# Windowed attention: sums from a column of ones, q and k normalised on GpSimd, maxima subtracted before 512-wide exponentials

## Chip, core and metric

The kernel runs on one core of one Trainium2 chip. The metric is the device time of one execution in microseconds (us). The engines are TensorE (PE; its weight loads are shown apart as PEld), VectorE (DVE), ScalarE (ACT), GpSimd (POOL) and SyncE (SP). They run side by side and meet at semaphores.

## What is computed

A two-layer decoder over 64 sequences of 128 tokens, 128 channels. The change touches only the local attention, which runs twice (`window0`, `window1`), once for each layer of the last block:

```python
def _layer(x, wqkv, qs, ksc, wo, lg, lb, w1, b1, w2, b2):
    h = shift_token(x)                       # second half of the channels, one token later
    q, k, v = jnp.split(h @ wqkv, 3, axis=-1)    # 8 heads of 64
    ...
    q = l2norm(q) * qs
    k = l2norm(k) * ksc
    q, k = rotary_xpos(q, k)
    o = local_attention(q, k, v)             # softmax over a masked window of keys
    x = x + o @ wo
    ...
```

## The kernel before

The program is a chain of phases. `phase_window` is the local attention; each of its five engine blocks is written by hand, and each engine runs its own list in that order. A step works on one sequence (128 tokens on the 128 partitions); there are 64, in 16 groups of four. Step s of the loop handles several sequences at once, each at its own stage: projections of sequence s-1, scores of s-2, exponentials of s-3, attention times V of s-4, and so on. After the last group `DRAIN` (7) more steps empty the pipeline. An engine's list has the same items in every step; what an engine waits for is written as `wait_ge` on counting semaphores.

One step, by engine, with the lines of the profile:

- PE: transposes of rotated q and k into pT (L2290), products K, V and Q from the transposed input `xs` (L2299, L2300, L2308), the mask as a bf16 product into the scores pS (L2315), scores of q times k (L2318; `kTm` holds k twice with one head's half zeroed, so that two heads share a product of 256 columns), transposes of the probabilities P (L2328), the transpose of the input (L2336), V times P for each head (L2345; 64 weight columns, heads in turn on the left and right half of the array), and the output projection (L2357).
- DVE: normalises k (L2463), adds the residual (L2473, which ends a sequence), sums P by head and inverts the sums (L2452, L2456), multiplies q and k by the rotary tables into A and B (L2440, L2443), sums the squares (L2448), clamps them (L2481), takes the row maxima of the scores (L2487) and multiplies them by q's inverse norm into `bias` (L2489).
- ACT: eight exponentials of 128 columns with per-head bias and scale (L2381), squares (L2371), and copies from PSUM (qT L2390, kTm L2394, oT L2402, V L2406, PT L2411, xs L2417 and L2418), then ln and exp for the inverse norms (L2423, L2425).
- POOL: multiplies P by the inverse sums (L2257), adds A and B (L2265), stores (L2269).

PSUM tiles are pQ, pK, pV, two pT, two pS and pO, a bank each.

## Time and profile before

| what | us |
|---|---|
| median of 3 runs | 3722.03 (3720.81 to 3723.74) |
| profiled execution, its own time | 3730.87 |
| its span (first to last instruction) | 3729.1 |
| first and last store of window0's sequences, R (L2473) in steady steps | 2137.8 and 2609.3 |
| PE busy in the span | 3083.3 |
| DVE busy | 2761.7 |
| ACT busy | 2539.7 |
| POOL busy | 1309.0 |

The two window phases take roughly 2030 to 2700 us and 2876 to 3545 us of the span; all else is the same program in both kernels. A busy time says how much of a stretch an engine was occupied; what sets a step's length is read from the order of the instructions inside one step and from who waits for whom.

### The profile page before, as it was taken

To read this page: it belongs to the slowest core of one execution; us is meant where nothing else is said; L and a number is where in the kernel's file an instruction comes from. 1 tells how busy PE (TensorE), PEld (TensorE's weight loads), DVE (VectorE), ACT (ScalarE), POOL (GpSimd) and SP (SyncE) were. 2 spreads that over 40 slices of the span, in tenths; PEclk is the share of its full clock that TensorE was granted. 3 is DMA by queue.
4 is the path that set the end of the run, shared out by engine and by line. 5 is a ranking of instruction groups with operands and counts; after the bars stand their busy time and mean duration, and the time that the engine had idled before them with its cause. 6 is when DMAs were issued, how large, how long until landed. Compare 5 with 4: busy or idle time off the path is not lost. (4 is left out here: it accounts for less than half of the span.)

```text
span 3729.1 us, 79673 instructions
## 1 busy us (share of the span) xinstructions
PE 3083.3 (83%) x23892; PEld 2192.5 (59%) x23892; DVE 2761.7 (74%) x7214; ACT 2539.7 (68%) x5664; POOL 1309.0 (35%) x1671
## 2 busy tenths in 40 slices
PE   6759998777997387888886888888898898888888
PEld 3326777456887265666554566666654566666654
DVE  6866666754665766888787888888754888888766
ACT  6647776544665245777675888888754788888855
POOL 0011121574444112333333444444421444444433
PEclk8869998898999698999998999999999999999999
DMA  4123333332222644555422000000011000000021
...
DMA packets 170819, 276.48 MB, mean 74 GB/s; under 512 B 26042, under 2 KB 100964, under 8 KB 169956
## 3 DMA queue, kind: packets, MB, share of 16 engines
...
## 5 line engine op out<-in xcount | busy, mean ns | idle before, releaser
L2257 POOL TENSOR_TENSOR window_P<-window_P,window_rec 128x512 f32<-128x512 f32 x256 | 265.7, 1038 | 573.3 <-DVE window_rec L2456 573.3
L2381 ACT ACTIVATE window_P<-window_pS,window_bias,window_rn 128x128 f32<-128x128 f32 x1024 | 371.7, 468 | 5.7 <-DVE window_bias L2489 2.8
L2265 POOL TENSOR_TENSOR window_rot<-window_A,window_B 128x512 f32<-128x512 f32 x256 | 326.0, 1273 | 133.4 <-DVE window_B L2443 133.4
L2318 PE MATMUL window_pS<-window_kTm,window_qT 128*128 128x256 f32 x1024 | 268.5, 385 | 0.0
L2452 DVE TENSOR_REDUCE window_total<-window_P 128x4 f32<-128x512 f32 x256 | 175.5, 686 | 108.8 <-ACT window_P L2381 108.8
L2411 ACT ACTIVATE window_PT<-window_pT 128x512 f32<-128x512 f32 x256 | 139.1, 596 | 171.5 <-PE window_pT L2328 171.5
L1750 DVE SCALAR_TENSOR_TENSOR moe_Hf<-moe_pU,moe_act_g 128x512 f32<-128x512 f32 x208 | 143.4, 689 | 141.0 <-PE moe_pU L1496 86.4
L1607 ACT ACTIVATE moe_act_g<-moe_pG 128x512 f32<-128x512 f32 x208 | 125.8, 605 | 153.0 <-PE moe_pG L1496 107.5
L2318 PEld LDWEIGHTS window_pS<-window_kTm,window_qT 128*128 128x128 f32 x1024 | 199.6, 195 | 36.9 <-issue 1.1
L1428 POOL DMA_INDIRECT expert_rows<-moe_y,moe_xt x144 | 150.4, 1044 | 169.4 <-ACT moe_y L1562 130.4
L809 DVE TENSOR_REDUCE cross_top<-cross_pS 128x4 f32<-128x308 f32 x256 | 121.6, 477 | 118.4 <-PE cross_pS L623 111.1
L2315 PE MATMUL window_pS<-window_maskb,window_identb 128*128 128x512 bf16 x256 | 99.6, 389 | 115.4 <-ACT window_kTm L2394 115.3
L984 POOL TENSOR_TENSOR cross_shifted<-cross_shifted,cross_top 128x308 f32<-128x308 f32 x128 | 89.0, 695 | 281.3 <-DVE cross_top L1198 281.3
L1048 PE MATMUL cross_pT<-cross_ident,cross_P 128*77 128x128 f32 x1024 | 160.0, 279 | 30.7 <-ACT cross_P L1153 28.6
L2487 DVE TENSOR_REDUCE window_neg_max<-window_pS 128x4 f32<-128x512 f32 x256 | 174.3, 681 | 5.9 <-PE window_pS L2318 5.9
L750 ACT ACTIVATE cross_P<-cross_pE 77x512 f32<-77x512 f32 x256 | 147.1, 592 | 45.3 <-PE cross_pE L641 42.0
L1159 ACT ACTIVATE cross_PT<-cross_pT 77x512 f32<-77x512 f32 x256 | 150.4, 587 | 38.1 <-PE cross_pT L1048 36.7
L2448 DVE TENSOR_REDUCE window_ss<-window_sq 128x8 f32<-128x512 f32 x256 | 173.2, 677 | 0.0
L1153 ACT ACTIVATE cross_P<-cross_shifted 128x308 f32<-128x308 f32 x256 | 117.8, 460 | 76.9 <-POOL cross_shifted L984 46.3
L2290 PEld LDWEIGHTS window_pT<-window_ident,window_rot 128*128 128x128 f32 x1024 | 124.5, 142 | 76.9 <-issue 66.2
L2345 PE MATMUL window_pO<-window_PT,window_V 128*64 128x128 f32 x2048 | 140.2, 277 | 32.4 <-ACT window_PT L2411 32.2
L2290 PE MATMUL window_pT<-window_ident,window_rot 128*128 128x128 f32 x1024 | 154.8, 274 | 6.8 <-POOL window_rot L2265 6.8
...
## 6 DMA issues: line engine op xcount, KB each, us to landing
...
```

The costliest lines, as they stand in the source:

```text
L750: nc.scalar.activation(P[q][:, :], pE[q % 2][0:S2, :], ACT.Exp).then_inc(exp_done, 1)
L1048: last = nc.tensor.transpose(pT[t % 2][0:S2, r * S:(r + 1) * S], P[t][:, r, :], ident[:, :])
L1159: nc.scalar.activation(PT[q][:, :], pT[q % 2][0:S2, :], ACT.Copy).then_inc(pt_copied, 1)
L1428: pool.indirect_dma_start(returned, bass.IndirectOffsetOnAxis(ap=xt[m % 4][:, j, D:D + 1].bitcast(U32), axis=0), y[m % 2][:, j, :], None). ...
L2257: nc.gpsimd.tensor_tensor(P[i][:, h, :], P[i][:, h, :], rec[:, h].unsqueeze(2).to_broadcast([S, 4, S]), ALU.mult).then_inc(p_normed, 1)
L2265: nc.gpsimd.tensor_tensor(rot[j][i][:, :, :], A[j][:, :, :], Bm[j][:, :, :], ALU.add).then_inc(rot_done, 1)
L2290: last = nc.tensor.transpose(pT[j][:, c, :], rot[j][i][:, 2 * c:2 * c + 2, :].rearrange("p h d -> p (h d)"), ident[:, :])
L2318: last = nc.tensor.matmul(pS[j][:, 2 * c:2 * c + 2, :], qT[:, 2 * j + c, :], kTm[:, 2 * j + c, :, :], start=False, stop=(c == 1), skip_gro ...
L2381: nc.scalar.activation(P[i][:, h, :], pS[h // 4][:, h % 4, :], ACT.Exp, bias=bias[:, h:h + 1], scale=rn[i][:, h:h + 1]).then_inc(exp_done, 1)
L2448: nc.vector.reduce_sum(ss[:, WH * j:WH * j + WH], sq[j][:, :, :], AX.X).then_inc(ss_done, 1)
L2452: nc.vector.reduce_sum(total[:, 4 * j:4 * j + 4], P[i][:, 4 * j:4 * j + 4, :], AX.X).then_inc(total_done, 1)
L2487: nc.vector.tensor_reduce(neg_max[:, h], pS[j][:, :, :], AX.X, ALU.max, negate=True).then_inc(max_done, 1)
```

## The change

It rewrites `phase_window`:

- V gets a 65th column of ones for each head, so that P times V gives the softmax sum too. The product is turned round: the transposed P is the stationary operand (128 columns), V the moving one (65 columns). The results lie in the first 260 columns of pO (even heads) and of pV (odd heads). DVE inverts the sums and scales the results there into `on`, which PE transposes back through pT[0] for the output projection.
- DVE subtracts the row maximum from the scores (512 wide) into P, and ACT takes two exponentials of 512 columns in place. The sums and the scaling of P by POOL go.
- POOL normalises both q and k; q is no longer scaled in the exponential.
- The scores use each head's 64 partitions as rows of the array (qT[r], kT[r], r = 0:64 or 64:128), heads in turn, 16 instructions of 128 columns in place of 8 of 256; kTm's halves go.
- The input transpose becomes two products of 64 weight columns (ident and a shifted ident), into columns 260 to 387 of pO; xs and oT get two buffers.
- DVE's three table multiplications become one of 1024 columns, its two sums of squares one, and the clamp a maximum over pairs.
- `DRAIN` is 8.

```diff
...
+        xs = [sb(f"xs{i}", [D, S]) for i in range(2)]
+        sq, ss, floor = sb("sq", [S, 2 * WH, WD]), sb("ss", [S, 2 * WH, 2]), sb("floor", [S, 2 * WH])
...
+        AB = [sb(f"AB{j}", [S, 2, WH, WD]) for j in range(2)]
...
+        V = [sb(f"V{b}", [S, WH, HEAD_COLS]) for b in range(GB)]
...
+        pQ, pK, pV, pO = (ps(n, [S, 512]) for n in ("pQ", "pK", "pV", "pO"))
         pT = [ps(f"pT{i}", [128, 4, S]) for i in range(2)]
-        pS = [ps(f"pS{i}", [S, 4, S]) for i in range(2)]
-        pO = ps("pO", [128, PAIRS, S])
+        pS = [ps(f"pS{j}", [S, PAIRS, S]) for j in range(2)]
+        outs = [p[:, 0:PAIRS * HEAD_COLS].rearrange("p (c d) -> p c d", d=HEAD_COLS) for p in (pO, pV)]
+        pX = pO[:, X_AT:X_AT + S]
...
+            def normalise(n, i, at, j):
+                pool.wait_ge(rn_done, n + 1)
+                pool.wait_ge(rot_added, n * 4 + 2 * at + 2)
+                nc.gpsimd.tensor_tensor(rot[j][i][:, :, :], rot[j][i][:, :, :],
+                                        rn[i][:, WH * j:WH * j + WH].unsqueeze(2).to_broadcast([S, WH, WD]), ALU.mult).then_inc(normed, 1)
+
+            def add(n, i, at, j):
+                pool.wait_ge(ab_done, n * 2 + at + 1)
+                if seq(n - 2):
+                    pool.wait_ge(t_ready, (n - 2) * 2 + at + 1)
+                for to, fr in ((h0, h1), (h1, h0)):
+                    nc.gpsimd.tensor_tensor(rot[j][i][:, :, to], AB[j][:, 0, :, to], AB[j][:, 1, :, fr], ALU.add).then_inc(rot_added, 1)
+
...
+                if seq(s - 2):
+                    normalise(s - 2, b % 2, 0, 1)
+                    normalise(s - 2, b % 2, 1, 0)
                 if seq(s - 1):
...
+                    add(s - 1, (b - 1) % 2, 0, 1)
+                    add(s - 1, (b - 1) % 2, 1, 0)
+                if b == 3 and there(g - 2):
...
+                    for j in (1, 0):
+                        pe.wait_ge(exp_done, n * EXPS + (1 if j else EXPS))
...
+                        for c in range(PAIRS):
+                            last = nc.tensor.transpose(pT[j][:, c, :], P[i][:, j, c, :], ident[:, :])
+                        last.then_inc(pt_ready, 1)
...
-                    nc.tensor.transpose(pV[:, 0:S], x[u][:, b, :], ident[:, :]).then_inc(xt_ready, 1)
+                        pe.wait_ge(xs_copied, s)
+                    if seq(s - 5):
+                        pe.wait_ge(on_done, (s - 5) * 2 + 1)
+                    nc.tensor.matmul(pX[0:64, :], x[u][:, b, 0:64], ident[:, :], start=True, stop=True)
+                    nc.tensor.matmul(pX[64:128, :], x[u][:, b, 64:128], shift[:, :], start=True, stop=True).then_inc(xt_ready, 1)
+                if seq(s - 1):
+                    n, i = s - 1, (b - 1) % 2
+                    pe.wait_ge(xs_copied, n + 1)
+                    if seq(n - 1):
+                        pe.wait_ge(ab_done, (n - 1) * 2 + 1)
+                    nc.tensor.matmul(pK[:, :], xs[i][:, :], wqkv[:, INNER:2 * INNER], start=True, stop=True).then_inc(k_ready, 1)
+                    if seq(s - 5):
+                        pe.wait_ge(on_done, (s - 5) * 2 + 2)
+                    elif seq(n - 1):
+                        pe.wait_ge(v_copied, n)
+                    nc.tensor.matmul(pV[:, :], xs[i][:, :], wqkv[:, 2 * INNER:3 * INNER], start=True, stop=True).then_inc(v_ready, 1)
+                if seq(s - 2):
+                    n, i = s - 2, b % 2
...
+                    if seq(s - 4):
+                        pe.wait_ge(pt_copied, (s - 4) * 2 + 1)
...
+                    for c in range(PAIRS):
+                        last = nc.tensor.transpose(pT[1][:, c, :], rot[1][i][:, 2 * c:2 * c + 2, :].rearrange("p h d -> p (h d)"),
+                                                   ident[:, :])
+                    last.then_inc(t_ready, 1)
+                if seq(s - 1):
+                    n, i = s - 1, (b - 1) % 2
+                    if seq(s - 7):
...
+                    nc.tensor.matmul(pQ[:, :], xs[i][:, :], wqkv[:, 0:INNER], start=True, stop=True).then_inc(q_ready, 1)
...
+                    pe.wait_ge(normed, n * 2 + 2)
...
+                    for c in range(PAIRS):
+                        last = nc.tensor.transpose(pT[0][:, c, :], rot[0][i][:, 2 * c:2 * c + 2, :].rearrange("p h d -> p (h d)"),
+                                                   ident[:, :])
+                    last.then_inc(t_ready, 1)
...
+                    for j in range(2):
+                        nc.tensor.matmul(pS[j][:, :, :], identb[:, :], maskb[:, :].unsqueeze(1).to_broadcast([S, PAIRS, S]),
+                                         start=True, stop=False, skip_group_check=True)
                 if seq(s - 4):
...
+                    for at, j in enumerate((1, 0)):
+                        pe.wait_ge(pt_copied, n * 2 + at + 1)
+                        if seq(n - 1):
+                            pe.wait_ge(on_done, (n - 1) * 2 + j + 1)
+                        if j == 0 and seq(s):
+                            pe.wait_ge(xs_copied, s + 1)
+                        if j == 1 and seq(s - 1):
+                            pe.wait_ge(v_copied, s)
+                        for c in range(PAIRS):
+                            last = nc.tensor.matmul(outs[j][:, c, :], PT[:, j, c, :], V[b][:, 2 * c + j, :], start=True, stop=True)
+                        last.then_inc(pv_ready, 1)
+                if seq(s - 2):
+                    n = s - 2
+                    pe.wait_ge(t_copied, n * 2 + 2)
+                    for c in range(PAIRS):
+                        for j in range(2):
+                            r = slice(64 * j, 64 * j + 64)
+                            last = nc.tensor.matmul(pS[j][:, c, :], qT[r, c, :], kT[r, c, :], start=False, stop=(c == PAIRS - 1),
+                                                    skip_group_check=True)
+                            if c == PAIRS - 1:
+                                last.then_inc(s_ready, 1)
...
+                    pe.wait_ge(on_done, n * 2 + 2)
...
+                    for c in range(PAIRS):
+                        last = nc.tensor.transpose(pT[0][:, c, :], on[:, c, :, :].rearrange("p j d -> p (j d)"), ident[:, :])
+                    last.then_inc(ot_ready, 1)
...
+                        last = nc.tensor.matmul(pQ[:, 0:D], oT[b % 2][:, c, :], wo[:, c, :], start=(c == 0), stop=(c == PAIRS - 1))
...
-                    for h in range(WH):
-                        if h % 4 == 0:
-                            act.wait_ge(bias_done, n * 2 + h // 4 + 1)
-                        nc.scalar.activation(P[i][:, h, :], pS[h // 4][:, h % 4, :], ACT.Exp, bias=bias[:, h:h + 1],
-                                             scale=rn[i][:, h:h + 1]).then_inc(exp_done, 1)
+                    for at, j in enumerate((1, 0)):
+                        act.wait_ge(sub_done, n * 2 + at + 1)
+                        nc.scalar.activation(P[i][:, j, :, :], P[i][:, j, :, :], ACT.Exp).then_inc(exp_done, 1)
...
+                    n = s - 4
+                    for at, j in enumerate((1, 0)):
+                        act.wait_ge(pt_ready, n * 2 + at + 1)
+                        if seq(n - 1):
+                            act.wait_ge(pv_ready, (n - 1) * 2 + at + 1)
+                        nc.scalar.activation(PT[:, j, :, :], pT[j][:, :, :], ACT.Copy).then_inc(pt_copied, 1)
+                if seq(s):
+                    act.wait_ge(xt_ready, s + 1)
+                    if seq(s - 2):
+                        act.wait_ge(q_ready, s - 1)
+                    nc.scalar.activation(xs[b % 2][:, :], pX, ACT.Copy).then_inc(xs_copied, 1)
...
+                    nc.scalar.activation(V[(b - 1) % GB][:, :, 0:WD], pV[:, :].rearrange("p (h d) -> p h d", d=WD), ACT.Copy).then_inc(v_copied, 1)
...
+                    nc.scalar.activation(kT[:, :, :], pT[1][:, :, :], ACT.Copy).then_inc(t_copied, 1)
...
+                    nc.scalar.activation(oT[(b - 1) % 2][:, :, :], pT[0][:, :, :], ACT.Copy).then_inc(ot_copied, 1)
...
-                of4 = of[:, :].rearrange("p (h d) -> p h d", d=WD)
-                nc.vector.tensor_tensor(A[j][:, :, :], of4, tables[:, 2 * j, :].unsqueeze(1).to_broadcast([S, WH, WD]),
-                                        ALU.mult).then_inc(ab_done, 1)
...
+                nc.vector.tensor_tensor(AB[j][:, :, :, :], of[:, :].rearrange("p (h d) -> p h d", d=WD).unsqueeze(1).to_broadcast([S, 2, WH, WD]),
+                                        tables[:, 2 * j:2 * j + 2, :].unsqueeze(2).to_broadcast([S, 2, WH, WD]), ALU.mult).then_inc(ab_done, 1)
 
...
+                if seq(s - 5):
+                    n = s - 5
+                    dve.wait_ge(pv_ready, n * 2 + 2)
+                    for j in range(2):
+                        nc.vector.reciprocal(rec[:, j, :], outs[j][:, :, WD]).then_inc(rec_done, 1)
+                        dve.wait_ge(rec_done, n * 2 + j + 1)
+                        if seq(n - 1):
+                            dve.wait_ge(ot_ready, n)
+                        nc.vector.tensor_tensor(on[:, :, j, :], outs[j][:, :, 0:WD], rec[:, j, :].unsqueeze(2).to_broadcast([S, PAIRS, WD]),
+                                                ALU.mult).then_inc(on_done, 1)
+                if seq(s - 7):
...
+                    nc.vector.tensor_tensor(R[w][:, at, :], pQ[:, 0:D], xr[w][:, at, :], ALU.add).then_inc(summed, 1)
+                if seq(s - 1):
+                    n = s - 1
+                    rotate(n, 0, 1, pK)
+                    rotate(n, 1, 0, pQ)
+                    if seq(n - 1):
+                        dve.wait_ge(ss_max, n)
+                    nc.vector.reduce_sum(ss[:, :, 0], sq[:, :, :], AX.X).then_inc(ss_done, 1)
+                    dve.wait_ge(ss_done, n + 1)
+                    if seq(n - 1):
+                        dve.wait_ge(ln_done, n)
+                    nc.vector.tensor_reduce(floor[:, :], ss[:, :, :], AX.X, ALU.max).then_inc(ss_max, 1)
...
+                    for at, j in enumerate((1, 0)):
                         dve.wait_ge(s_ready, n * 2 + j + 1)
-                        nc.vector.tensor_reduce(neg_max[:, h], pS[j][:, :, :], AX.X, ALU.max, negate=True).then_inc(max_done, 1)
-                        dve.wait_ge(max_done, n * 2 + j + 1)
-                        nc.vector.tensor_tensor(bias[:, h], neg_max[:, h], rn[i][:, h], ALU.mult).then_inc(bias_done, 1)
+                        nc.vector.tensor_reduce(neg_max[:, j, :], pS[j][:, :, :], AX.X, ALU.max, negate=True).then_inc(max_done, 1)
+                        dve.wait_ge(max_done, n * 2 + at + 1)
+                        if seq(n - 2):
+                            dve.wait_ge(pt_ready, (n - 1) * 2)
+                        nc.vector.tensor_tensor(P[i][:, j, :, :], pS[j][:, :, :], neg_max[:, j, :].unsqueeze(2).to_broadcast([S, PAIRS, S]),
+                                                ALU.add).then_inc(sub_done, 1)
             ph.leave(dve, "dve")
 
 
@@ -2709,7 +2746,7 @@
```

PE, a steady step of window0 before, from k's transposes to the output projection (pT, pS: PSUM; the digit is the buffer):

```order
L2290 MATMUL window0_pT1<-window0_ident,window0_rot11 128x128 x4
L2308 MATMUL window0_pQ<-window0_wqkv,window0_xs 128x512
L2315 MATMUL window0_pS0<-window0_maskb,window0_identb 128x512
L2318 MATMUL window0_pS0<-window0_kTm,window0_qT 128x256 x2
L2315 MATMUL window0_pS1<-window0_maskb,window0_identb 128x512
L2318 MATMUL window0_pS1<-window0_kTm,window0_qT 128x256 x2
L2328 MATMUL window0_pT0<-window0_ident,window0_P1 128x128 x4
L2328 MATMUL window0_pT1<-window0_ident,window0_P1 128x128 x4
L2336 MATMUL window0_pV<-window0_ident,window0_x0 128x128
L2345 MATMUL window0_pO<-window0_PT,window0_V1 64x128 x8
L2357 MATMUL window0_pQ<-window0_wo,window0_oT 128x128 x4
```

PE after, from the transposes of P to the scores:

```order
L2293 MATMUL window_pT<-window_ident,window_P 128x128 x8
L2302 MATMUL window_pO<-window_ident,window_x 64x128
L2303 MATMUL window_pO<-window_shift,window_x 64x128
L2309 MATMUL window_pK<-window_wqkv,window_xs 128x512
L2314 MATMUL window_pV<-window_wqkv,window_xs 128x512
L2323 MATMUL window_pT<-window_ident,window_rot 128x128 x4
L2332 MATMUL window_pQ<-window_wqkv,window_xs 128x512
L2341 MATMUL window_pT<-window_ident,window_rot 128x128 x4
L2349 MATMUL window_pS<-window_maskb,window_identb 128x512 x2
L2362 MATMUL window_pV<-window_V,window_PT 128x65 x4
L2362 MATMUL window_pO<-window_V,window_PT 128x65 x4
L2370 MATMUL window_pS<-window_kT,window_qT 128x128 x8
```

The scores moved behind P times V, and P times V became 128 wide with 65 columns. The input transpose (L2302) now stands ahead of K, V and Q and behind the transposes of P.

DVE, a steady step of window0 before, from the table products to k's normalisation:

```order
L2440 TENSOR_TENSOR window0_A1<-window0_pK,window0_tables 128x512
L2443 TENSOR_TENSOR window0_B1<-window0_pK,window0_tables 128x8x32 x2
L2448 TENSOR_REDUCE window0_ss<-window0_sq1 128x8
L2440 TENSOR_TENSOR window0_A0<-window0_pQ,window0_tables 128x512
L2443 TENSOR_TENSOR window0_B0<-window0_pQ,window0_tables 128x8x32 x2
L2448 TENSOR_REDUCE window0_ss<-window0_sq0 128x8
L2481 TENSOR_SCALAR window0_ss<-window0_ss 128x16
L2487 TENSOR_REDUCE window0_neg_max<-window0_pS0 128x4
L2489 TENSOR_TENSOR window0_bias<-window0_neg_max,window0_rn0 128x4
L2487 TENSOR_REDUCE window0_neg_max<-window0_pS1 128x4
L2489 TENSOR_TENSOR window0_bias<-window0_neg_max,window0_rn0 128x4
L2463 TENSOR_TENSOR window0_rot11<-window0_rot11,window0_rn1 128x512
```

DVE after, from the last scaled result over the table products and maxima to the next:

```order
L2483 TENSOR_TENSOR window0_AB1<-window0_pK,window0_tables 128x1024
L2483 TENSOR_TENSOR window0_AB0<-window0_pQ,window0_tables 128x1024
L2512 TENSOR_REDUCE window0_ss<-window0_sq 128x16
L2516 TENSOR_REDUCE window0_floor<-window0_ss 128x16
L2521 TENSOR_REDUCE window0_neg_max<-window0_pS1 128x4
L2525 TENSOR_TENSOR window0_P0<-window0_pS1,window0_neg_max 128x512
L2521 TENSOR_REDUCE window0_neg_max<-window0_pS0 128x4
L2525 TENSOR_TENSOR window0_P0<-window0_pS0,window0_neg_max 128x512
L2491 RECIPROCAL window0_rec<-window0_pO 128x4
L2495 TENSOR_TENSOR window0_on<-window0_pO,window0_rec 128x4x64
L2491 RECIPROCAL window0_rec<-window0_pV 128x4
L2495 TENSOR_TENSOR window0_on<-window0_pV,window0_rec 128x4x64
```

The maxima and two subtractions now come directly ahead of the inversions and of `on`, the scaled results of an older sequence; in front of them stand the table products.

## Rows read from the trace of the kernel before

**Rows 1.** The page, part 1: busy time of each engine over the span.
```profile
PE 3083.3 (83%) x23892; PEld 2192.5 (59%) x23892; DVE 2761.7 (74%) x7214; ACT 2539.7 (68%) x5664; POOL 1309.0 (35%) x1671
```

**Rows 2.** Windows: stretch, length, busy us of PE, PEld, DVE, ACT, POOL, clock, DMA.
```profile
2130.00:2610.00 480.00, 428.31 (x2735) 303.88 (x2733) 417.54 (x911) 407.79 (x1006) 227.84 (x204) 1.00 0.06 20
3000.00:3480.00 480.00, 428.13 (x2731) 303.27 (x2729) 416.96 (x911) 407.65 (x1007) 227.01 (x204) 1.00 0.06 20
```

**Rows 3.** Line 2473, 2130 to 2610: count, min/median/max ns, first and last start.
```profile
L2473 DVE TENSOR_TENSOR window_R<-window_pQ,window_xr x48: 282/292/292, 2137.8 to 2609.3; 128x128 f32<-128x128 f32 x48
```

**Rows 4.** Timeline of DVE: start us, us, engine, line, operation, [idle before, releaser].
```profile
2410.36 0.69 DVE L2452 TENSOR_REDUCE window_total<-window_P 128x4 f32<-128x512 f32 x1 [0.50 <-ACT window_P L2381]
2411.08 0.18 DVE L2456 RECIPROCAL window_rec<-window_total 128x4 f32<-128x4 f32 x1
2411.18 0.69 DVE L2440 TENSOR_TENSOR window_A<-window_pK,window_tables 128x512 f32<-128x512 f32 x1
2411.78 0.75 DVE L2443 TENSOR_TENSOR window_B<-window_pK,window_tables 128x256 f32<-128x256 f32 x2
...
2415.01 0.77 DVE L2481 TENSOR_SCALAR window_ss<-window_ss 128x16 f32<-128x16 f32 x1
2415.69 0.68 DVE L2487 TENSOR_REDUCE window_neg_max<-window_pS 128x4 f32<-128x512 f32 x1
2416.40 0.16 DVE L2489 TENSOR_TENSOR window_bias<-window_neg_max,window_rn 128x4 f32<-128x4 f32 x1
```

**Rows 5.** Timeline of ACT in the same stretch.
```profile
2407.42 2.90 ACT L2381 ACTIVATE window_P<-window_pS,window_bias,window_rn 128x128 f32<-128x128 f32 x8
2410.18 0.64 ACT L2371 ACTIVATE window_sq<-window_pK 128x512 f32<-128x512 f32 x1
2410.65 0.64 ACT L2390 ACTIVATE window_qT<-window_pT 128x512 f32<-128x512 f32 x1
...
2415.30 1.08 ACT L2411 ACTIVATE window_PT<-window_pT 128x512 f32<-128x512 f32 x2 [1.33 <-PE window_pT L2328]
```

**Rows 6.** Timeline of PE in the same stretch (f32 products are two instructions each).
```profile
2408.48 1.02 PE L2299 MATMUL window_pK<-window_wqkv,window_xs 128*128 128x512 f32 x2
...
2410.20 0.60 PE L2290 MATMUL window_pT<-window_ident,window_rot 128*128 128x128 f32 x4
...
2412.49 0.39 PE L2315 MATMUL window_pS<-window_maskb,window_identb 128*128 128x512 bf16 x1 [0.83 <-ACT window_kTm L2394]
2412.72 1.03 PE L2318 MATMUL window_pS<-window_kTm,window_qT 128*128 128x256 f32 x4
...
2414.66 1.04 PE L2328 MATMUL window_pT<-window_ident,window_P 128*128 128x128 f32 x8
...
2416.04 1.09 PE L2345 MATMUL window_pO<-window_PT,window_V 128*64 128x128 f32 x16 [0.23 <-ACT window_PT L2411]
```

**Rows 7.** Timeline of PE's weight loads (PEld), 2416 to 2418.
```profile
2416.01 0.88 PEld L2345 LDWEIGHTS window_pO<-window_PT,window_V 128*64 128x64 f32 x16 [0.44 <-issue]
2417.06 0.97 PEld L2357 LDWEIGHTS window_pQ<-window_wo,window_oT 128*128 128x128 f32 x8 [0.17 <-issue]
2417.95 0.14 PEld L2290 LDWEIGHTS window_pT<-window_ident,window_rot 128*128 128x128 f32 x1
```

**Rows 8.** Timeline of POOL in the same stretch.
```profile
2411.34 1.04 POOL L2257 TENSOR_TENSOR window_P<-window_P,window_rec 128x512 f32<-128x512 f32 x1 [0.36 <-DVE window_rec L2456]
...
2414.46 1.28 POOL L2265 TENSOR_TENSOR window_rot<-window_A,window_B 128x512 f32<-128x512 f32 x1 [0.50 <-DVE window_B L2443]
```

**Rows 9.** Timeline of PEld in an earlier phase, products 8 columns wide.
```profile
651.49 1.83 PEld L1457 LDWEIGHTS moe_pO<-moe_wg,moe_xTf 128*128 128x128 f32 x8
```

**Rows 10.** Line 1457, whole span: ns min/median/max of one.
```profile
L1457 PEld LDWEIGHTS moe_pO<-moe_wg,moe_xTf x64: 333/333/337, 631.9 to 665.3; 128*128 128x128 f32 x64
```

**Rows 11.** Windows, 651.49 to 654: the clock stands after the five busy times.
```profile
651.49:654.00 2.51, 2.51 (x14) 2.51 (x14) 1.85 (x15) 1.08 (x2) 0.00 (x0) 0.50 0.00 0
```

295 lines of the change are left out of this document (103 added, 192 removed).

## The prediction

> **What bounds the kernel now.** I read the page's busy times first: PE 83%, DVE 74%, ACT 68%, POOL 35% of the span [rows 1]. No engine is full, so the windows come next. In steady stretches of the two phases the clock is 1.00 and, for 48 steps in 480 us, a step holds 8.9 us of PE, 8.7 of DVE, 8.5 of ACT and 4.7 of POOL [rows 2]. A step lasts (2609.3 - 2137.8) / 47 = 10.03 us [rows 3]. So what sets it is a round trip, seen in the timelines: ACT's eight exponentials take 2.90 us [rows 5], DVE waits 0.50 for the second half of them, sums and inverts, and goes without a gap through tables, squares, clamp and maxima to the bias [rows 4], which releases the next exponentials. PE waits 0.83 and 0.23 us in it [rows 6], ACT 1.33 [rows 5].
>
> **What the change removes.** Two sums of 0.69, a clamp of 0.77, two bias products of 0.16, k's scaling (0.69, as L2440) leave DVE [rows 4]. It gains two subtractions (512 from PSUM, like L2440), two scalings of 256 and wider tables. Spacing of 512-wide operations is 0.60 us (2411.18 to 2411.78), of 256-wide 0.33 (two in 0.75, the last lasting 0.42), so 0.27 for 256 elements more: 1024 elements take 1.14 us of the engine and last 1.23 [rows 4]. Sum for a step: scalings and inversions 2 x (0.21 + 0.33), residual 0.25, tables 2 x 1.14, squares 1.26, pair maximum 0.1 to 0.2, maxima and subtractions 2 x (0.71 + 0.60): 7.8 us, about a us less than now. ACT: ten 512-wide operations at 0.48 to 0.52 [rows 5] and three small ones, 5.8 us for 8.5. POOL: two scalings at 1.04 and two additions at 1.28 [rows 8], 4.7, as now. By these three alone the step would shrink. PE's work grows, and the round trip is another one.
>
> **PE's terms.** A transpose costs 0.11 (eight in 1.04, of which the last lasts 0.27, so 0.16 pass after its last column), a 512-wide f32 product 0.86 (two instructions, 0.43 apart), the mask 0.22 [rows 6].
> - P times V. Now 16 instructions from 2416.04 to 2417.13 [rows 6]; less the tail 0.93 us, heads side by side in halves of the array. After, each has 128 weight columns and only 65 moving ones, and no halves. The nearest row is a product of 8 columns with 128 x 128 f32 weights: eight loads in 1.83, the last 0.33, so 1.50 / 7 = 0.214 us each, however few columns follow [rows 9, 10], at clock 0.50 [rows 11]. That is 1.2 GHz; at 2.4 it is 0.107, near the 0.11 of the output projection (eight loads from 2417.06 to 2417.95) [rows 7]. 16 x 0.107 = 1.7 us; the ends are 0.9 (today's spacing) and 1.8. I take 1.7, from the row whose load also outlasts the product.
> - Scores. Now 8 x 0.215 = 1.7 (four in 1.03) [rows 6]. After, 16 of half as many columns on row halves in turn: 0.86 if the halves overlap, 1.7 if not. No row has row halves; column halves do overlap in L2345, so I take 0.86.
> - Change of array shape. The last column of L2345 is through at 2417.13 - 0.16 = 2416.97; the next load starts at 2417.06 and needs 0.107: 0.20 us lost [rows 6, 7]. Before there is one such place behind P times V and one ahead of it that lies in a wait. After, the input transpose and the scores are both split: two changes (0.4 us) stand on PE's path.
> - The transposes of `on` add 0.44, the input transpose 0.15.
> PE's own sum: transposes 0.87 + 0.87 + 0.44, input 0.27, K, V, Q 2.58, mask 0.43, P times V 1.7, scores 0.86, output 0.89, changes of shape 0.8: 9.7 us against about 8.7 by the same terms now.
>
> On overlap the Trainium skill (TensorE: Matmul & The Clock Gate, Part 3) has matmuls of different row groups run concurrently. No run here shows it; by it the scores are 0.86, without it 1.7.
>
> **The new round trip.** PE's input transpose of step s writes beside the even heads' sums in pO, so it waits for the first scaling `on` of s-5. On DVE that stands behind the maxima and subtractions of s-3, which wait for the scores that PE ends late in step s-1. K, V, Q, P times V and the next scores all stand behind the input transpose. So once a step this chain closes:
> 1. DVE: maximum 0.68 + 0.03, subtraction 0.60, again both, inversion 0.18 + 0.03, scaling 0.42 [rows 4]: 3.25.
> 2. To PE 0.11 (PT's first half ends at 2415.90, the load starts at 2416.01) [rows 5, 7], input transpose 0.27, change of shape 0.20: 0.58.
> 3. K to k's transposes. They wait for PT's odd half to leave pT[1], and ACT copies it behind the square of K: K 0.86 + 0.16 + 0.04, square 0.48, copy 0.60, to PE 0.11, load 0.11: 2.36, of which K and V cover 1.72 and the rest is a new stall of 0.6.
> 4. k's transposes 0.43, Q 0.86, q's 0.43, mask 0.43: 2.15.
> 5. P times V 1.7.
> 6. Change of shape 0.20, scores 0.86, tail and signal 0.20: 1.26.
> Sum 11.3 us. While DVE runs part 1, PE has only `on`'s transposes, the output projection and P's transposes (2.2) and then stands for about a us. POOL's normalising ends some 3 us ahead of its use, the exponentials a whole step: both are hidden, and if POOL took 2 us longer nothing would move.
>
> A second chain is close: parts 1 and 2, 3, then k's transposes and Q with tail (1.5), Q's square 0.63, table 1.14, squares 1.26, pair maximum 0.1: 10.9 us. It decides if P times V is cheaper than I say. The clamp L2481 took 0.77 us for 16 elements and ended 0.03 behind POOL's addition (2414.46 + 1.28) [rows 4, 8]; its replacement I price at 0.1 to 0.2, since it looks like a wait for POOL and not like work; if the 0.77 were the operation's own, this chain would be 11.5 and the two would be level.
>
> The Trainium skill (SBUF - State Buffer) has GpSimd and certain DVE operations exclude each other on a shared port for a whole instruction; the row agrees. By it the new maximum over pairs, a reduction, costs its own 0.1 to 0.2; without it 0.77.
>
> **The sum.** The step goes from 10.03 to 11.3, +1.27. Of 64 steps in a phase the chain closes in some 56: it needs five sequences in flight, and at the end K, V and Q are gone and the drain's steps are short, which about pays for the one step more. 1.27 x 112 = +142 us. The profiled execution took 3730.9, 8.9 above the median 3722.0, so 3873 there and 3864 as a median. Set-up changes by a us or two (POOL's two casts no longer stand ahead of the first product).
>
> **The rivals.**
> - A, the chain as summed: 3864, with 3825 to 3900 for errors of 0.3 us in a step. For it: every term but one has a row.
> - B, row halves do not overlap: the scores cost 0.86 more, the step is 12.0 to 12.2, 3725 + 112 x 2.05 = about 3950. For it: nothing in the trace shows row halves at work. Against: column halves overlap.
> - C, P times V is near 1.0 or the stall of part 3 is absent, and the second chain or what is left of the first decides: 10.6 to 10.9, 3786 to 3820. For it: the price is carried over from another clock. Against: loads of this shape never come closer than 0.107 here.
> - D, the other side: the round trip hides. If DVE's scaling reached PE before PE has ended its 2.2 us of other work, that is if parts 1 and 3 together were 1.6 us shorter (two maxima and two subtractions at half their price), PE's own sum 9.7 would set the step: 3722 - 0.33 x 112 = 3685. For it: all three other engines are relieved, and PE idles in today's step 1.1 us too. Against: reads of 512 from PSUM take 0.68 in every row.
> - E, gains and losses cancel: near 3722, only by an accident of D and C.
> The lists do what the words say; a change without effect is not to be had.
>
> **How the numbers follow.** A 0.58, B 0.12, C 0.16, D 0.09, E 0.03, beyond B 0.02. The forecast is A's 3864. The range from 3775 to 3960 takes in A, B and C, 0.86 of the cases, since their bounds touch. A measurement of this kernel tells 0.2% (7.4 us) from no change; faster by more than that: D 0.09; within it 0.03; slower: A, B, C and beyond, 0.88.
>
> **What the profile after would show.** PE's input transpose waits 1 us for `on` in every step, and k's transposes 0.6 for ACT's PT: the chain. P times V: 16 instructions in 1.7 us, else C. Scores: the pS0 and pS1 instructions in pairs in 0.86 us, else B. ACT idles over 4 us in a step and DVE over 3. A clamp of 0.2 us. If instead PE runs without a gap, it is D. What would make the sum wrong altogether is a clock below 1.00 in the steady stretch, as PE streams fewer columns than now; the gaps of today's step do not lower it [rows 2].

## The result, and the profile after

The changed kernel takes 3886.53 us (median of 4 runs, 3884.84 to 3890.79), the kernel before, on the same chip, 3722.89 (3720.81 to 3724.29). The ratio is 1.0439, 95% interval 1.0425 to 1.0453: slower by 163.6 us, where 142 were forecast. The profiled execution took 3885.84.

The page's busy times come first (as [rows 1]), then the windows (as [rows 2]: stretch, length, busy us of PE, PEld, DVE, ACT, POOL, clock, DMA), then the residual's line in the same stretch (as [rows 3]) and over each of the two phases.

```profile
PE 3194.0 (82%) x25812; PEld 2331.6 (60%) x25812; DVE 2624.9 (68%) x6460; ACT 2217.7 (57%) x4640; POOL 1335.7 (34%) x1919
```
```profile
2130.00:2610.00 480.00, 411.83 (x2991) 305.64 (x2989) 318.75 (x543) 251.09 (x543) 208.38 (x262) 1.00 0.05 17
3000.00:3480.00 480.00, 412.90 (x3016) 308.02 (x3016) 319.81 (x541) 250.96 (x544) 207.91 (x261) 1.00 0.05 17
```
```profile
L2505 DVE TENSOR_TENSOR window_R<-window_pQ,window_xr x42: 278/280/282, 2131.8 to 2603.8; 128x128 f32<-128x128 f32 x42
L2505 DVE TENSOR_TENSOR window_R<-window_pQ,window_xr x64: 278/280/292, 2085.7 to 2771.9; 128x128 f32<-128x128 f32 x64
L2505 DVE TENSOR_TENSOR window_R<-window_pQ,window_xr x64: 278/280/292, 3009.4 to 3698.4; 128x128 f32<-128x128 f32 x64
```

A step takes (2603.8 - 2131.8) / 41 = 11.51 us, for 10.03. The clock stays at 1.00. In the 480 us DVE is busy 98.8 us less than before and ACT 156.7 us less, in part because only 42 steps begin in place of 48. A step holds 318.75 / 480 x 11.51 = 7.6 us of DVE for 8.7 and 6.0 of ACT for 8.5, so both stand still for a larger part of a longer step. PE has 9.9 us in a step, and no engine is full.

The chain of waits over one step (start, us, what; a piece runs to its own end; "issue" is time that nothing in the profile explains, mostly an operation that overlaps the next, or a signal under way) shows where the step closes:

```profile
2401.40 0.84 PE window_pV L2362 x8
2402.24 0.89 PE window_pO L2362 x8
2403.14 1.14 PE window_pS L2370 x16
...
2404.30 0.70 DVE window_neg_max L2521
...
2405.63 0.69 DVE window_neg_max L2521
...
2406.96 0.18 DVE window_rec L2491
...
2407.16 0.43 DVE window_on L2495
...
2407.73 0.29 PE window_pO L2302
...
2408.17 1.07 PE window_pK L2309 x2
...
2409.82 0.60 ACT window_PT L2426
2410.42 0.14 issue
2410.56 0.63 PE window_pT L2323 x4
...
```

It goes from the scores through maxima, subtractions and the first scaling to the input transpose, K, ACT's copy of PT and back over PE's list. These are the forecast's six parts, in its order. The waits of the same kernel, 2200 to 2600 (engine, line waited for: us in total, times, longest), name the two places at which PE stands:

```profile
PE window_pO L2302 <- DVE window_on L2495: 40.6, 35, 1.3
PE window_pT L2323 <- ACT window_PT L2426: 16.4, 35, 0.5
```

1.16 us and 0.47 us a step, the second with its own cause on ACT. The timelines of PE, ACT and DVE in this step give the terms (start, us, engine, line, operation, [idle before, releaser]):

```profile
2401.24 1.00 PE L2362 MATMUL window_pV<-window_V,window_PT 128*128 128x65 f32 x8
2402.08 1.06 PE L2362 MATMUL window_pO<-window_V,window_PT 128*128 128x65 f32 x8
2403.07 1.16 PE L2370 MATMUL window_pS<-window_kT,window_qT 64*128 64x128 f32 x16
...
2407.73 0.29 PE L2302 MATMUL window_pO<-window_ident,window_x 128*64 128x128 f32 x1 [1.15 <-DVE window_on L2495]
...
2409.07 1.02 PE L2314 MATMUL window_pV<-window_wqkv,window_xs 128*128 128x512 f32 x2
2410.56 0.63 PE L2323 MATMUL window_pT<-window_ident,window_rot 128*128 128x128 f32 x4 [0.47 <-ACT window_PT L2426]
2411.02 0.60 PE L2332 MATMUL window_pQ<-window_wqkv,window_xs 128*128 128x512 f32 x1
```
```profile
2407.07 0.63 ACT L2417 ACTIVATE window_P<-window_P 128x512 f32<-128x512 f32 x1 [0.63 <-DVE window_P L2525]
2409.32 0.60 ACT L2408 ACTIVATE window_sq<-window_pK 128x512 f32<-128x512 f32 x1 [1.62 <-PE window_pK L2309]
2409.82 1.08 ACT L2426 ACTIVATE window_PT<-window_pT 128x512 f32<-128x512 f32 x2
```
```profile
2403.59 0.19 DVE L2516 TENSOR_REDUCE window_floor<-window_ss 128x16 f32<-128x32 f32 x1
2404.30 0.69 DVE L2521 TENSOR_REDUCE window_neg_max<-window_pS 128x4 f32<-128x512 f32 x1 [0.53 <-PE window_pS L2370]
```

As in the forecast, 0.16 us pass after a group's last column. P times V runs from 2401.24 to 2402.08 + 1.06 - 0.16 = 2402.98, so 1.74 us. K's first column is at 2409.07 - 0.86 = 2408.21, k's transposes' at 2411.02 - 0.43 = 2410.59. So the parts are:

| part | forecast | measured |
|---|---|---|
| 1 maxima, subtractions, first scaling | 3.25 | 3.28 (2404.30 to 2407.58) |
| 2 input transpose, to K's first column | 0.58 | 0.63 (to 2408.21) |
| 3 K to k's transposes | 2.36 | 2.38 (to 2410.59) |
| 4 k's transposes, Q, q's, mask | 2.15 | 2.16 |
| 5 P times V | 1.7 | 1.74 |
| 6 scores, to the first maximum | 1.26 | 1.32 (2402.98 to 2404.30) |
| step | 11.3 | 11.51 |

### The profile page after: what moved, and what is told of

It is laid out like the page before. It is cut to its first block, busy times and chain, and to the rows that moved or that the text cites. A ratio compares the mean times of both kernels' runs of the same rounds, so it can differ in the third digit from the quotient of the medians.

```text
span 3884.3 us, 83067 instructions
## 1 busy us (share of the span) xinstructions
PE 3194.0 (82%) x25812; PEld 2331.6 (60%) x25812; DVE 2624.9 (68%) x6460; ACT 2217.7 (57%) x4640; POOL 1335.7 (34%) x1919
## 4 chain that ended last, share of the span: by engine, by line
PE 30%; DVE 9%; issue 8%; ACT 2%; POOL 1%; ACTq 0%; DVEq 0%; DMA 0%; POOLq 0%; SPq 0%
DVE window_neg_max L2521 5%; PE window_pS L2370 4%; PE window_pK L2309 3%; PE window_pO L2362 3%; PE window_pQ L2332 3%; PE window_pV L2362 3%; PE geglu_pO L2643 2%; PE geglu_pG L2631 2%; PE geglu_pA L2635 2%; PE window_pT L2323 2%; ACT window_PT L2426 2%; PE window_pT L2341 1%; PE window_pS L2349 1%; DVE window_on L2495 1%; PE window_pO L2302 1%
## 5 line engine op out<-in xcount | busy, mean ns | idle before, releaser
L2258 POOL TENSOR_TENSOR window_rot<-window_AB 128x256 f32<-128x256 f32 x512 | 360.8, 726 | 579.4 <-DVE window_AB L2483 420.5
L2250 POOL TENSOR_TENSOR window_rot<-window_rot,window_rn 128x512 f32<-128x512 f32 x256 | 261.1, 1040 | 241.8 <-ACT window_rn L2462 241.8
L2454 ACT ACTIVATE window_oT<-window_pT 128x512 f32<-128x512 f32 x128 | 76.4, 597 | 403.4 <-PE window_pT L2384 403.4
L2483 DVE TENSOR_TENSOR window_AB<-window_pK,window_tables 128x1024 f32<-128x1024 f32 x128 | 156.7, 1224 | 208.1 <-ACT window_sq L2408 208.1
L2483 DVE TENSOR_TENSOR window_AB<-window_pQ,window_tables 128x1024 f32<-128x1024 f32 x128 | 156.7, 1225 | 196.6 <-ACT window_sq L2408 162.9
L2417 ACT ACTIVATE window_P<-window_P 128x512 f32<-128x512 f32 x256 | 161.3, 630 | 87.5 <-DVE window_P L2525 85.4
L2408 ACT ACTIVATE window_sq<-window_pK 128x512 f32<-128x512 f32 x128 | 76.3, 596 | 196.5 <-PE window_pK L2309 196.5
L2525 DVE TENSOR_TENSOR window_P<-window_pS,window_neg_max 128x512 f32<-128x512 f32 x256 | 177.0, 692 | 11.3
L2302 PE MATMUL window_pO<-window_ident,window_x 128*64 128x128 f32 x256 | 53.5, 291 | 155.4 <-DVE window_on L2495 139.8
L1048 PEld LDWEIGHTS cross_pT<-cross_ident,cross_P 128*77 128x77 f32 x1024 | 121.7, 148 | 60.0 <-issue 37.2
L2323 PEld LDWEIGHTS window_pT<-window_ident,window_rot 128*128 128x128 f32 x512 | 54.7, 142 | 168.5 <-issue 156.1
L2512 DVE TENSOR_REDUCE window_ss<-window_sq 128x16 f32<-128x1024 f32 x128 | 154.7, 1209 | 0.0
```

Of the source, the lines that this page charges most:

```text
L1048: last = nc.tensor.transpose(pT[t % 2][0:S2, r * S:(r + 1) * S], P[t][:, r, :], ident[:, :])
L2250: nc.gpsimd.tensor_tensor(rot[j][i][:, :, :], rot[j][i][:, :, :], rn[i][:, WH * j:WH * j + WH].unsqueeze(2).to_broadcast([S, WH, WD]), ALU ...
L2258: nc.gpsimd.tensor_tensor(rot[j][i][:, :, to], AB[j][:, 0, :, to], AB[j][:, 1, :, fr], ALU.add).then_inc(rot_added, 1)
L2417: nc.scalar.activation(P[i][:, j, :, :], P[i][:, j, :, :], ACT.Exp).then_inc(exp_done, 1)
L2483: nc.vector.tensor_tensor(AB[j][:, :, :, :], of[:, :].rearrange("p (h d) -> p h d", d=WD).unsqueeze(1).to_broadcast([S, 2, WH, WD]), table ...
L2512: nc.vector.reduce_sum(ss[:, :, 0], sq[:, :, :], AX.X).then_inc(ss_done, 1)
```

## The experiments

All start from the changed kernel and change one thing, unless it is said otherwise. Times are medians; the kernel before ran beside them, with medians of 3723.3 to 3725.6, up to 2.7 us above its 3722.9 in the result, so a difference from 3886.53 is known to some 3 us. "Step" is the residual's line as above.

**K ahead of the input transpose.** The chain should open where K waits for `on` without needing it.

```diff
+                    nc.tensor.matmul(pK[:, :], xs[i][:, :], wqkv[:, INNER:2 * INNER], start=True, stop=True).then_inc(k_ready, 1)
...
                     nc.tensor.matmul(pX[0:64, :], x[u][:, b, 0:64], ident[:, :], start=True, stop=True)
...
-                    nc.tensor.matmul(pK[:, :], xs[i][:, :], wqkv[:, INNER:2 * INNER], start=True, stop=True).then_inc(k_ready, 1)
```

> Edit: on PE the product K moves ahead of the input transpose, so it no longer stands behind the wait for `on`. Theory (a chain that closes once per step sets it, DVE's scaling to input transpose to K to rotations to scores to maxima): K needs only the copy xs, which was made a step before, so part 2 of the chain (.63 us with its semaphore) and the stall of .47 us in front of k's transposes leave it, and the scaling's .63 of part 1 too. The chain then falls under PE's own work and PE waits little: step 10.0 to 10.2 us instead of 11.51, 112 steps, 3886 - 150 to 170 = 3715 to 3740 us, near the kernel before. Wait of the input transpose (window_pO, L2302) under .3 us a step. Rival (PE's longer work, P times V and the changes of array shape, sets the step): 11.4 to 11.5, 3870 to 3886 us, and the wait only moves to another instruction of PE.

3717.32 us (ratio to before 0.998, 0.997 to 0.9989), step 10.10: one product moved gives back 169 us, the whole loss and a little more. The rival is out. But the text expected too much of one thing: the scaling and the input transpose did not leave the chain. In its chain of waits V, behind the input transpose, is where it closes now:

```profile
2407.61 0.44 DVE window_on L2497
...
2408.18 0.29 PE window_pO L2308
...
2408.63 1.13 PE window_pV L2316 x2
```

What left is K (its columns are 0.86) and the stall of 0.47 behind it, together most of the 1.41 us a step.

**The scaling a step earlier, on DVE**, behind the clamp and ahead of the maxima; it was first in DVE's list.

```diff
-        rec, on = sb("rec", [S, 2, PAIRS]), sb("on", [S, PAIRS, 2, WD])
+        rec, on = sb("rec", [S, 2, PAIRS]), [sb(f"on{i}", [S, PAIRS, 2, WD]) for i in range(2)]
...
-                if seq(s - 5):
-                    n = s - 5
+                if seq(s - 4):
+                    n, i = s - 4, b % 2
                     dve.wait_ge(pv_ready, n * 2 + 2)
```

> Edit: DVE inverts and scales the attention output in the step in which PE made it, behind the clamp and ahead of the maxima, into one of two `on` buffers, instead of after the maxima of that step. Theory (closed chain): inversion and scaling (.21 + .42, the second pair outside the chain as before) leave part 1, and the input transpose finds `on` done; the chain that is left runs from the subtraction's end through the exponentials and the transposes of P. Step about 10.2 us, 3886 - 1.3 x 112 = 3740 us, range 3715 to 3775. Wait of the input transpose under .3 us. Rival (PE's own work sets the step): 3870 to 3886 us. Second rival (the inversion now waits for P times V in the same step and holds DVE back, so the maxima start later): part of the gain is lost, 3780 to 3850 us, with DVE waiting at the inversion for PE.

3747.59 us (1.0058, 1.0039 to 1.0076), step 10.33. The input transpose no longer appears among the waits. The chain that is left passes both scalings, the maxima, the second exponential, K's square, the copy of PT, k's transposes, Q, Q's square, its table product and the sums of squares. DVE has no wait at the inversion: the second rival fell. So the two scalings did not leave the chain that sets the step; they now stand in one that ends like the forecast's second chain, with Q's square, table and squares.

**The score products with halves apart.** Part 6 rests on their overlap.

```diff
-                    for c in range(PAIRS):
-                        for j in range(2):
+                    for j in range(2):
+                        for c in range(PAIRS):
                             r = slice(64 * j, 64 * j + 64)
```

> Edit: the 16 score products are issued as eight of rows 0 to 63 and then eight of rows 64 to 127, instead of in turn. Nothing else changes, and DVE's first maximum waits for all 16 either way. Theory (products on different row halves run beside each other): they took 1.16 us in turn, and take .107 each one behind another = 1.7 us apart; the scores stand in the chain, so the step grows by .5 to .6 us, 112 x .55 = 62, 3935 to 3955 us. Rival (they don't overlap at all and 1.16 us is what 16 short products take): no change, 3880 to 3895 us.

3948.93 us: +62.4, step (2607.9 - 2139.2) / 39 = 12.02. In its chain of waits the scores are 0.51 longer than above, and the step is 0.51 longer:

```profile
2410.19 1.65 PE window_pS L2370 x16
```

So products on the two row halves do run side by side, in part, and all of the scores stand in the chain. The Trainium skill (TensorE: Matmul & The Clock Gate, Part 3: Packing small matmuls) has row groups run concurrently; by 1.14 against 1.65 this case agrees, with a third saved, not half.

**PT copied ahead of K's square on ACT.**

```diff
-                if seq(s - 1):
-                    square(s - 1, 0, 1, pK, k_ready)
                 if seq(s - 4):
...
                         nc.scalar.activation(PT[:, j, :, :], pT[j][:, :, :], ACT.Copy).then_inc(pt_copied, 1)
+                if seq(s - 1):
+                    square(s - 1, 0, 1, pK, k_ready)
```

> Edit: ACT copies the transposed P ahead of the square of K, instead of behind it. Theory (part 3 of the chain holds a stall of k's transposes behind that copy, .47 us): the stall goes, and the step is 11.51 - .47 = 11.04, or less if the square of K, which then follows the copies at once, doesn't delay the rotation; 10.6 to 11.05 us, 3785 to 3835 us. Wait of k's transposes (window_pT, L2323) for the copy of PT under .1 us. Rival (the stall is cover for the wait for POOL's rotation, which ends there anyway): step 11.4 to 11.5, 3875 to 3890 us, and L2323 waits for POOL instead. Second rival (the square of K now comes later and takes the rotation's table product with it): slower than 3890 us.

3806.18 us (1.0217, 1.02 to 1.0234), step 10.85, 0.66 less. The wait of L2323 is gone, and so is the detour in part 3: V runs from 2401.59 to 2402.45 in the chain, and k's transposes follow without a gap. The gain is more than the 0.47, since part 3 shrinks from 2.38 to the columns of K and V, 1.72. The stall was real, and both rivals fall.

**Without the maxima.**

```diff
-                        nc.vector.tensor_reduce(neg_max[:, j, :], pS[j][:, :, :], AX.X, ALU.max, negate=True).then_inc(max_done, 1)
-                        dve.wait_ge(max_done, n * 2 + at + 1)
```

> Edit: the row maxima are left out (the number that is added to the scores is set once, to -8), so DVE does only the two additions in the pair of steps max and subtraction. Theory (closed chain): both maxima, .70 us each, stand in part 1 of the chain and leave it, 11.51 - 1.40 = 10.1 us, where PE's own work of 9.6 to 9.7 us is still under it: 3886 - 1.4 x 112 = 3730 us, range 3722 to 3745. Rival (the second chain, squares, tables and row sums at 10.9 us, is next): 3886 - .6 x 112 = 3818 us. Rival (PE's own work sets the step now): 3875 us and over.

3725.63 us: -160.9 for 1.40 us of DVE's work a step. Step (2601.8 - 2138.9) / 45 = 10.29, a little over the 10.1 expected, and DVE is no longer in the chain of waits. It runs over PE's list and, as its one detour, ACT's copy of PT:

```profile
2406.74 1.07 PE window_pK L2309 x2
...
2408.39 0.60 ACT window_PT L2426
...
2409.12 0.63 PE window_pT L2323 x4
```

PE waits here for nothing but that copy, 0.47 us a step, so its own work is 10.29 - 0.47 = 9.8 us, for 9.7 forecast, and the two together are what lies below the chain.

**The clamp as before.**

```diff
-                    nc.vector.tensor_reduce(floor[:, :], ss[:, :, :], AX.X, ALU.max).then_inc(ss_max, 1)
+                    nc.vector.tensor_scalar(floor[:, :], ss[:, :], 1e-24, None, ALU.max).then_inc(ss_max, 1)
```

> Edit: the clamp at 1e-24 is again one tensor_scalar over the 16 packed row sums, as before the change, instead of a reduce over pairs with a constant. Theory (it waits for the port while GpSimd adds, and DVE has slack there): its row shows .6 to .8 us a piece instead of .19, and the total doesn't move, 3880 to 3895 us, since DVE waits there for other engines over 2 us a step and the closed chain doesn't pass the clamp. Rival (the reciprocal root stands in the chain): +.6 us a step, 3950 us. Rival (what made it long was not GpSimd but something that the change removed): row at .1 us, total unchanged.

3889.82 us, no change. The clamp's row (duration min/median/max), this run's timelines of DVE and POOL, and last the addition of the changed kernel:

```profile
L2516 DVE TENSOR_SCALAR window_floor<-window_ss x128: 345/363/448, 2033.7 to 3679.4; 128x16 f32<-128x16 f32 x128
```
```profile
2405.35 0.36 DVE L2516 TENSOR_SCALAR window_floor<-window_ss 128x16 f32<-128x16 f32 x1
```
```profile
2404.27 1.41 POOL L2258 TENSOR_TENSOR window_rot<-window_AB 128x256 f32<-128x256 f32 x2 [1.34 <-DVE window_AB L2483]
```
```profile
2402.51 1.41 POOL L2258 TENSOR_TENSOR window_rot<-window_AB 128x256 f32<-128x256 f32 x2 [1.34 <-DVE window_AB L2483]
```

The addition ends at 2405.68 and the clamp 0.03 later (0.04 in [rows 4, 8]). It takes 0.36, not 0.77 and not the 0.6 to 0.8 expected, and here it begins only 0.33 ahead of POOL's end. That fits a wait for POOL, though no run has the clamp without the addition. The Trainium skill (SBUF — State Buffer, Who interferes with whom) has certain DVE operations and GpSimd exclude each other on a shared port; the row agrees. The reduction in the changed kernel, 2403.59 to 2403.78, lies wholly inside an addition (2402.51 to 2403.92) and takes 0.19 all the same. Since 0.17 us more of DVE's time here costs nothing, the clamp is not in the chain: DVE waited 0.53 behind it.

**P times V with 33 of 65 columns.** The kernel leaves out half of each head's values.

```diff
-  last = nc.tensor.matmul(outs[j][:, c, :], PT[:, j, c, :], V[b][:, 2 * c + j, :], start=True, stop=True)
+  last = nc.tensor.matmul(outs[j][:, c, 32:WD + 1], PT[:, j, c, :], V[b][:, 2 * c + j, 32:WD + 1], start=True, stop=True)
```

> Edit: P times V computes 33 of the 65 columns of each head (32 of the values and the column of ones), and DVE's scaling writes those 32 twice, so its width is as before; the other half of the values is left out. Theory (the 16 products take .107 us each for their weight load of 128 columns, not for what they move): part 5 stays at 1.7 us, the step at 11.4 to 11.5, 3875 to 3890 us. Rival (the moved columns set it): part 5 halves to .9 us and the step falls by .8, 3795 us.

3886.98 us, step 11.49. The first eight took 0.97 us for 1.00, the other eight 1.06 as after the change:

```profile
2403.88 0.97 PE L2362 MATMUL window_pV<-window_V,window_PT 128*128 128x33 f32 x8
2404.69 1.06 PE L2362 MATMUL window_pO<-window_V,window_PT 128*128 128x33 f32 x8
```

Half of the moved columns are worth nothing. That the weight loads, which kept their size, set the pace is the reading that is left: instructions as such can follow each other faster, as the 16 scores in 1.14 us show.

**Narrow exponentials.** The widening is the change's largest saving on ACT; this undoes it alone.

```diff
-                        nc.scalar.activation(P[i][:, j, :, :], P[i][:, j, :, :], ACT.Exp).then_inc(exp_done, 1)
+                        for c in range(PAIRS):
+                            last = nc.scalar.activation(P[i][:, j, c, :], P[i][:, j, c, :], ACT.Exp)
+                        last.then_inc(exp_done, 1)
```

> Edit: the exponentials are again 128 wide, eight a step in place of two of 512, everything else as after the change. ACT does about 1.4 us more a step (eight at .335 against two at .63). Theory (ACT idles 1.6 us between the exponentials and the square of K, and no exponential stands in the closed chain): no change, 3880 to 3895 us, and the wait of the square of K for PE falls from 1.62 us to under .6. Rival (the exponentials are still in what sets the step): +1.3 us a step, 4030 us; half of it, 3955 us, if only the second one is.

3902.83 us, +16.3, outside what was expected, but the step is (2599.4 - 2138.9) / 40 = 11.51, unchanged. In this run the first residual comes 6.8 us later than in the changed kernel's trace (2092.5 for 2085.7), and the two phases last 5.7 and 2.4 us longer from first to last. The exponentials are outside the steady chain; what they cost lies in filling and emptying the pipeline, which the expectation left out. The square of K's wait was 1.34 us, not under 0.6, as four exponentials lasted 0.91 together and not four times 0.335:

```profile
2402.67 0.91 ACT L2418 ACTIVATE window_P<-window_P 128x128 f32<-128x128 f32 x4 [0.35 <-DVE window_P L2527]
2404.92 0.60 ACT L2408 ACTIVATE window_sq<-window_pK 128x512 f32<-128x512 f32 x1 [1.34 <-PE window_pK L2309]
```

**One plain input transpose.**

```diff
-  nc.tensor.matmul(pX[0:64, :], x[u][:, b, 0:64], ident[:, :], start=True, stop=True)
-  nc.tensor.matmul(pX[64:128, :], x[u][:, b, 64:128], shift[:, :], start=True, stop=True).then_inc(xt_ready, 1)
+  nc.tensor.transpose(pX, x[u][:, b, :], ident[:, :]).then_inc(xt_ready, 1)
...
-  nc.scalar.activation(xs[b % 2][:, :], pX, ACT.Copy).then_inc(xs_copied, 1)
+  nc.scalar.activation(xs[b % 2][0:64, :], pX[0:64, :], ACT.Copy)
+  nc.scalar.activation(xs[b % 2][64:128, 1:S], pX[64:128, 0:S - 1], ACT.Copy).then_inc(xs_copied, 1)
```

> Edit: alone of the four parts of the run without stalls, the input is turned by one plain transpose, ACT copies its halves apart (one column further for the upper one), nothing is reordered. Theory (the two half transposes stand in part 2 of the chain with .5 us, and the change back to the full array makes K's first product .2 us longer: K 1.05 against Q's .86): part 2 with K falls by .4 to .6 us and nothing takes its place, 3886 - 112 x .5 = 3830 us, range 3818 to 3845. Rival (the change of shape costs nothing by itself, only the .2 us of extra products): 3860 us and over. Rival (ACT's second copy, .3 us, holds back V's, k's and q's copies and those are in the chain): 3880 us and over.

3855.36 us, -31.2, step 11.25: 0.26 and not 0.4 to 0.6, near the rival that the change of shape costs little by itself. The timelines of PE and of its loads, and last a load of the faster run below, say why:

```profile
2402.80 0.30 PE L2302 MATMUL window_pO<-window_ident,window_x 128*128 128x128 f32 x1 [1.15 <-DVE window_on L2499]
2402.94 1.10 PE L2310 MATMUL window_pK<-window_wqkv,window_xs 128*128 128x512 f32 x2
2403.87 1.02 PE L2315 MATMUL window_pV<-window_wqkv,window_xs 128*128 128x512 f32 x2
```
```profile
2402.77 0.14 PEld L2302 LDWEIGHTS window_pO<-window_ident,window_x 128*128 128x128 f32 x1 [1.36 <-issue]
```
```profile
2404.11 0.14 PEld L2317 LDWEIGHTS window_pO<-window_ident,window_x 128*128 128x128 f32 x1 [0.25 <-DVE window_on L2501]
```

K's first column is at 2403.87 - 0.86 = 2403.01, 0.21 behind the start of the plain transpose. With the two halves it was 0.48 (2407.73 to 2408.21), so 0.27 are saved, as the step shows. The expectation had taken 0.4 or more, but behind the wait the plain transpose costs 0.21 too, for 0.11 in a stream (below). Its load starts 0.03 ahead of it here, at the end of the wait, and 0.42 ahead of it in the stream; this fits, and is not shown apart.

**Three reorderings, and all four edits.** K, then V, then the input transpose; DVE scales the odd heads (pV) first and V waits for these alone; PT is copied first. The second run adds the plain transpose.

```diff
+                        pe.wait_ge(on_done, (s - 5) * 2 + 1)
+                    nc.tensor.matmul(pV[:, :], xs[i][:, :], wqkv[:, 2 * INNER:3 * INNER], start=True, stop=True).then_inc(v_ready, 1)
...
-                        pe.wait_ge(on_done, (s - 5) * 2 + 1)
+                        pe.wait_ge(on_done, (s - 5) * 2 + 2)
                     nc.tensor.matmul(pX[0:64, :], x[u][:, b, 0:64], ident[:, :], start=True, stop=True)
...
-                    for j in range(2):
+                    for at, j in enumerate((1, 0)):
                         nc.vector.reciprocal(rec[:, j, :], outs[j][:, :, WD]).then_inc(rec_done, 1)
```

> Edit: the run without stalls with the half transposes put back: only the three reorderings. Tells how its 220 us split. Theory (PE's own work sets the step, half transposes and two changes of shape are .4 of it): 9.5 + .4 = 9.9 us, 3700 to 3718 us, close to the run in which only K was moved (3717). Rival (the half transposes are hidden under other waits, the reorderings alone give it all): 3660 to 3680 us.

> Edit: four reorderings and one replacement together. PE: product K, then product V, then the input transpose, then k's transposes. DVE scales head 1 of each pair first, and V waits for that one alone. ACT copies the transposed P ahead of the square of K. The input is turned by one plain transpose; ACT copies its halves apart and one column further for the upper one, in place of the two half transposes with a shifted unit matrix. Theory (with the chain opened PE's own work sets the step; of that the two half transposes with their changes of shape are .3 to .4): about 9.5 us, 3886 - 2.0 x 112 = 3662 us, range 3650 to 3680; PE waits under .3 us a step. Rival (DVE's round, maxima, subtraction, first scaling, V, scores, still closes at 9.9): 3700 to 3715 us. Rival (the second copy on ACT holds back k's and q's copies): over 3715 us.

3715.98 us (0.998, 0.997 to 0.9989), step 10.08, and 3665.24 us (0.9837, 0.9824 to 0.9851), step (2607.1 - 2133.4) / 49 = 9.67: this version beats both kernels, by 58.9 and 221.3 us. Both times are where the theory put them, but its cause is only nearly right. The first run is no faster than the one that moves K alone (3717.32, step 10.10): once K is moved, the rest of the reordering gives nothing that can be measured. PE still waits in every step, here in the faster one:

```profile
2403.56 1.13 PE L2309 MATMUL window_pV<-window_wqkv,window_xs 128*128 128x512 f32 x2 [0.20 <-DVE window_on L2501]
2404.53 0.27 PE L2317 MATMUL window_pO<-window_ident,window_x 128*128 128x128 f32 x1
2404.64 0.60 PE L2326 MATMUL window_pT<-window_ident,window_rot 128*128 128x128 f32 x4
2405.07 1.02 PE L2335 MATMUL window_pQ<-window_wqkv,window_xs 128*128 128x512 f32 x2
```

So the round over DVE still sets the step, with PE's own work 0.2 us below it. The plain transpose is worth 50.7 us here, more than the 31.2 alone: in a stream it takes 0.11 (2404.53 to 2404.64) for 0.37 of the half transposes (2402.18 to 2402.55 in the run of reorderings), k's transposes behind it 0.43 for 0.49, and from V's start to it 0.97 pass for 1.06: 0.41 in all, as the step shows.

## Why the prediction was right, and where it was off

- **What bounds it.** The new round trip closes once a step through the six parts as forecast, and 3886.5 lies in case A's own 3825 to 3900. Shown by undoing it at four points: K moved (-1.41 us a step), scaling moved (-1.18), stall removed (-0.66), maxima removed (-1.22). Work added outside it (clamp, exponentials) leaves the step at 11.51.
- **The terms.** Each was 0.01 to 0.06 short: together 0.2 us a step, with no single culprit. The largest are part 6, where the scores and the change of shape took 1.14 (their piece of the chain) for 0.86 + 0.20, and part 2 with 0.63 for 0.58.
- **P times V at 0.107 a product**, carried over from the 1.2 GHz row: 1.74 measured, and the narrow run shows that the moved columns don't set it. Case C's first half fell.
- **Row halves**: they overlap, case B fell. It would have come out at 3949 us, by the run with halves apart, where the forecast said about 3950 for a penalty of 0.86; the penalty is 0.51 on a step already 0.2 longer. With the change of shape the scores took 1.14 in turn, for 1.06, and 1.65 apart, for 1.9, so that the total agrees is in part luck.
- **Change of shape**, 0.20: on the path the split transpose with its change of shape took 0.48 to K's first column, for 0.27 + 0.20, but a plain one takes 0.21 there, not 0.11. So some 0.1 of these terms belongs to any transpose behind the wait. It did no harm, as part 2 was summed whole.
- **Case D** asked for 1.6 us less in the chain and gave 3685. With 1.4 less the kernel took 3725.6: D had left out ACT's stall, which stays when DVE's share goes, and PE's own work is 9.8.
- **The second chain** was put at 10.9. DVE stands 0.53 between the pair maximum and the first row maximum, so it closes at 11.51 - 0.53 = 10.98.
- **DVE's sum.** The terms listed for DVE add up to 7.6 or 7.7 us, not to the 7.8 written; 7.6 was measured. The forecast does not use it.
- **The clamp**: replacement 0.19, priced 0.1 to 0.2; that it had waited for POOL fits what its run shows.
- **The count of steps, 112.** This term was too large. Profile against profile the kernel lost 155.0 us, and 1.48 x 112 would be 166. From first to last residual the phases last 686.2 and 689.0 us, for 611.1 and 609.5 before: +154.6, which is 1.48 x 104.5. The residual's line over the first phase before, over its first 58 sequences, and over those after the change:

```profile
L2473 DVE TENSOR_TENSOR window_R<-window_pQ,window_xr x64: 282/292/295, 2088.1 to 2699.2; 128x128 f32<-128x128 f32 x64
L2473 DVE TENSOR_TENSOR window_R<-window_pQ,window_xr x58: 282/292/292, 2088.1 to 2659.2; 128x128 f32<-128x128 f32 x58
L2505 DVE TENSOR_TENSOR window_R<-window_pQ,window_xr x58: 278/280/282, 2085.7 to 2741.9; 128x128 f32<-128x128 f32 x58
```

So the chain closes in 57 of the 63 intervals (656.2 us for 571.1), close to the 56 forecast, and the drain is what was mispriced: it was only to pay for the one step more. The last six intervals take 30.0 us for 40.0 in this phase and 32.9 for 38.5 in the other, which gives 15.6 back. The two errors, +24 for the step and -11 for the count, left +13 on the 142; that they have opposite signs is luck.

- **The offset.** 8.9 us between profile and median were carried over. Beside the experiments the kernel before ran between 3717.9 and 3730.9 us, so its profiled execution was merely a long one; after the change profile and median are 0.7 apart. That is the other 9 us of the miss.
- **The sights.** The input transpose waits 1.16 (forecast 1), k's transposes 0.47 (0.6; 2.38 - 1.72 = 0.66 with the load and the signal), clock 1.00. ACT is idle (1 - 251.09 / 480) x 11.51 = 5.5 us a step, DVE 3.9, over the 4 and 3 named.
